# SyncE holds the bulk transfers until x's first pair has landed; x's third pair ahead of the query weights; the high key products split off and put first

**Profiler page.** One profiled execution on the slowest core, in us unless ns is written; L12 is line 12 of the kernel. 1 busy time (PEld: TensorE's weight loads), 2 busy tenths in 40 slices (PEclk: granted clock), 3 DMA queues, 4 the chain that ended last, 5 costly groups with the idle time before them and its releaser, 6 DMA issues.

```text
span 79.3 us, 1730 instructions; the slowest of 8 cores (78.5 to 79.3 us)
## 1 busy us (share of the span) xinstructions
PE 72.8 (92%) x633; PEld 59.1 (75%) x633; DVE 52.3 (66%) x129; ACT 49.5 (62%) x104; POOL 42.4 (53%) x45
## 2 busy tenths in 40 slices
PE   3998599899999989999999999999999999999930
PEld 1333486688978977997897896799979898898810
DVE  0094496989577996939849849575929639872260
ACT  4203459197682999799699399679969676312010
POOL 3048367629999209953933913997199306225000
PEclk9999999999999999999999999999999999999999
DMA  0987999999999999999961000000000000000001
GB/s 8 305 123 261 287 339 324 323 319 314 345 311 331 306 331 352 356 347 283 304 249 46 0 0 0 0 0 8 0 0 8 0 0 0 8 0 0 0 0 66
DMA packets 4439, 12.40 MB, mean 156 GB/s; under 512 B 496, under 2 KB 976, under 8 KB 4432
## 3 DMA queue, kind: packets, MB, share of 16 engines
q1 hardware_dynamic: 4288, 12.16, 48.4%
q10 hardware_dynamic: 144, 0.15, 0.6%
HBM read 12.17 MB, written 0.13 MB: 155 GB/s over the span
## 4 chain that ended last, share of the span: by engine, by line
PE 73%; DVE 8%; DMA 8%; POOL 3%; SPq 2%; issue 1%; ACT 0%; DVEq 0%; POOLq 0%
PE ps L491 12%; PE ps L438 11%; PE ps L343 9%; DMA probs<-xk 8%; PE ps L344 8%; PE ps L345 8%; PE ps L455 6%; PE ps L482 5%; PE ps L505 3%; DVE probs L748 3%; PE ps L389 2%; PE ps L399 2%; PE ps L393 2%; POOL ln_t L854 2%; DVE probs L692 2%
## 5 line engine op out<-in xcount | busy, mean ns | idle before, releaser
L884 POOL TENSOR_TENSOR up_lo<-up_w,up_hi 128x704 fp32r<-128x704 f32 x16 | 27.0, 1702 | 17.8 <-ACT up_hi L648 17.8
L735 DVE TENSOR_REDUCE negmax<-ps 128x1 f32<-128x1024 f32 (+3 forms) x12 | 12.0, 1042 | 4.7 <-PE ps L443 4.7
L491 PE MATMUL ps<-down_w,hid_t 128*128 128x256 f32 (+1 forms) x50 | 12.3, 381 | 0.0
L648 ACT ACTIVATE up_hi<-up_w 128x704 fp32r<-128x704 f32 x16 | 12.1, 789 | 0.0
L343 PE MATMUL ps<-up_hi,xo_hi 128*128 128x352 f32 x32 | 11.3, 354 | 0.0
L345 PE MATMUL ps<-up_hi,xo_lo 128*128 128x352 f32 x32 | 10.3, 323 | 0.0
L344 PE MATMUL ps<-up_lo,xo_hi 128*128 128x352 f32 x32 | 10.3, 321 | 0.0
L491 PEld LDWEIGHTS ps<-down_w,hid_t 128*128 128x128 f32 (+1 forms) x50 | 9.0, 190 | 0.8
L638 ACT ACTIVATE hid_t<-ps 128x384 f32<-128x384 f32 (+1 forms) x9 | 4.1, 457 | 8.3 <-PE ps L482 8.3
L537 PE MATMUL ps<-zeros 128*128 128x512 bf16 x20 | 7.0, 509 | 1.3 <-POOL zeros L845 1.3
L599 ACT ACTIVATE probs<-ps,negmax 128x1024 f32<-128x1024 f32 (+3 forms) x8 | 6.3, 797 | 1.3 <-DVE negmax L735 1.3
(11 more groups left out here) (123 smaller groups left out, 151.0 us busy)
## 6 DMA issues: line engine op xcount, KB each, us to landing
up_w<-w SPq DMA_DIRECT2D x8, 704.0 KB, 16.0
down_w<-w SPq DMA_DIRECT2D x6, 384.0 KB, 16.9
probs<-xk SPq DMA_DIRECT2D x3, 256.0 KB, 6.7
down_w<-w SPq DMA_DIRECT2D x3, 256.0 KB, 12.6
up_w<-w SPq DMA_DIRECT2D x2, 352.0 KB, 8.0
x<-xk SPq DMA_DIRECT2D x1, 256.0 KB, 3.0
wraw<-wk SPq DMA_DIRECT2D x1, 256.0 KB, 5.9
wraw<-wq SPq DMA_DIRECT2D x1, 256.0 KB, 6.8
```

The source lines that it names most:

```text
L491: last = nc.tensor.matmul(bank(B_ACC, E), hid_t[0:m, u % 2, n], down_w[0:m, CHUNK0[u] + n], start=u == 0 and n == 0, stop=m == LAST)
L648: nc.scalar.activation(up_hi[:, u % 2, e], up_w[:, u % SLOTS, e], ACT.Copy).then_inc(s_uphi, 1)
L735: nc.vector.tensor_reduce(negmax[:, c, n[0]:n[-1] + 1], scored(s, c), axis=X, op=ALU.max, negate=True).then_inc(s_max, 1)
L884: pool.tensor_tensor(out=up_lo[:, u % 2, e], in0=up_w[:, u % SLOTS, e], in1=up_hi[:, u % 2, e].bitcast(F32), op=ALU.subtract).then_inc(s_u ...
```

**Starting point.**

- time, median of 3 runs: 81.56 us (81.46 to 81.83)
- the profiled execution's own time: 81.42 us
- its span (slowest core): 79.3 us; the cores lie between 78.5 and 79.3
- PE busy: 72.8 us (92%)
- DVE, ACT, POOL busy: 52.3, 49.5, 42.4 us
- granted TensorE clock: 1.0 (0.997 on cores 3 and 7)
- DMA: 12.40 MB, nearly all of it in the first 44 us

**Computes.**

```python
# x: (1, 1024, 256), all float32
xn = layernorm(x)                                   # no gain, no bias
q, k, v = xn @ Wq, xn @ Wk, xn @ Wv                 # 8 heads, two halves of 16, values of 32
a1 = softmax(causal(q1 @ k1.T / 4)); a2 = softmax(causal(q2 @ k2.T / 4))
o = a1 @ v - lam * (a2 @ v)                         # lam from four vectors of 16
s = (rms_norm_by_head(o) * g * (1 - LAMBDA_INIT)) @ Wo
w = top4_of_16(sigmoid(xn @ gate_w.T) + bias)       # within the 2 best of 4 groups, normalised
y = sum_e w_e * ((silu(xn @ w1[e]) * (xn @ w3[e])) @ w2[e])
z = (silu(xn @ sw1) * (xn @ sw3)) @ sw2             # shared expert, width 352
out = x + s * silu(y + z)
```

**Change tried.** Four things are done together. SyncE waits for the arrival of x's first pair after it has issued x, Wk and Wq, so that unit 0's weights and all that follows are issued behind that wait; and x's third pair is issued ahead of Wq. The high-by-high product of the keys becomes a part of its own (keys_high), which for the first chunk comes ahead of unit 0 and of tiles 4 to 7. Wk's high part is made on DVE instead of ACT. The banks of the first tile, the logits, the zeros and the transposes are moved so that this order is possible, and the four lists of order are written anew, also behind the first stage.

```diff
...
-B_T, B_UP, B_ACC = 4, 5, 7
-B_KEYS = {(0, 0): 4, (0, 1): 0, (1, 0): 1, (1, 1): 2}
+B_OWN, B_T, B_UP, B_ACC = 3, 4, 5, 7
+B_KEYS = {(0, 0): 4, (0, 1): 3, (1, 0): 1, (1, 1): 2}
+B_XT = ((0, 1), (2, 0))
...
 ORDER = {
     "pe": listed("""
-        zeros 0, zeros 1, zeros 2, zeros 3, x_transposed 0, zeros 4, zeros 5, queries, x_transposed 1, x_transposed 2, zeros 6, x_transposed
-        3, logits, up 0 0, up 0 1, x_transposed 4, x_transposed 5, x_transposed 6, x_transposed 7, keys 0 0, keys 0 1, keys 1 0, keys 1 1,
-        values_in 0, scores 0, hidden_t 0, up 1 0, values_in 1, up 1 1, values_in 2, scores 1, hidden_t 1, up 2 0, down 0, transpose 0 0, up
...
+        zeros 0, zeros 1, zeros 2, zeros 3, x_transposed 0, zeros 4, zeros 5, zeros 6, logits, x_transposed 1, x_transposed 2, x_transposed
+        3, queries, keys_high 0 0, keys_high 0 1, up 0 0, x_transposed 4, up 0 1, x_transposed 5, x_transposed 6, x_transposed 7, keys 0 0,
+        keys 0 1, keys_high 1 0, keys_high 1 1, keys 1 0, keys 1 1, hidden_t 0, values_in 0, up 1 0, scores 0, up 1 1, values_in 1,
...
     "act": listed("""
-        own, normalise 1, own_keys, queries, lambda, x_transposed 0, logits, normalise 5, wk_parts, normalise 7, x_transposed 1, wv_parts,
-        tanh 0, keys 0 0, split_up 1 0, keys 0 1, keys 1 0, keys 1 1, split_up 1 1, split_up 2 0, values_in 0, hidden_t 0, exponentials 0 0,
...
+        lambda, own, normalise 1, own_keys, logits, x_transposed 0, normalise 5, normalise 7, queries, wv_parts, x_transposed 1, tanh 0,
+        keys 0 0, split_up 1 0, keys 0 1, keys 1 0, split_up 1 1, keys 1 1, hidden_t 0, split_up 2 0, split_up 2 1, split_up 3 0, values_in
...
     "dve": listed("""
-        stats 0, lambda_dots, stats 1, root 0, normalise 3, stats 2, queries, stats 3, root 2, own, root 3, own_keys, normalise 6,
-        x_transposed 0, route_scores, route_groups, x_transposed 1, lambda, keys 0 0, keys 0 1, keys 1 0, keys 1 1, hidden 0, maxima 0 0,
...
+        stats 0, lambda_dots, stats 1, root 0, wk_parts, own, normalise 3, stats 2, stats 3, root 2, x_transposed 0, root 3, normalise 6,
+        route_scores, lambda, own_keys, x_transposed 1, queries, hidden 0, keys 0 0, keys 0 1, keys 1 0, keys 1 1, route_groups,
...
     "pool": listed("""
-        root 0, normalise 0, root 1, normalise 2, root 2, normalise 4, root 3, wk_lo, bf_masks, wv_lo, split_up 1 0, set_apart 3, set_apart
...
+        root 0, normalise 0, root 1, normalise 2, wk_lo, root 2, normalise 4, root 3, wv_lo, bf_masks, set_apart 3, split_up 1 0, split_up 1
...
             sp.dma_start(xn[:, 2:4], xk[1]).then_inc(d_x[1], 16)
             sp.dma_start(wraw[:, 1], wk).then_inc(d_wk, 16)
+            sp.dma_start(xn[:, 4:6], xk[2]).then_inc(d_x[2], 16)
             sp.dma_start(wraw[:, 0], wq).then_inc(d_wq, 16)
-            sp.dma_start(xn[:, 4:6], xk[2]).then_inc(d_x[2], 16)
             sp.dma_start(xn[:, 6:8], xk[3]).then_inc(d_x[3], 16)
+            sp.wait_ge(d_x[0], 16)
...
+            def keys_high(ch, g):
+                dims = slice(g * P, (g + 1) * P)
+                pe.wait_ge(s_wkhi, 1)
+                pe.wait_ge(s_placedhi, 1)
+                if (ch, g) == (0, 1):
+                    pe.wait_ge(s_xolo, 1)
+                if (ch, g) == (1, 0):
+                    pe.wait_ge(s_xlo, KH)
+                if (ch, g) == (1, 1):
+                    pe.wait_ge(s_xlo, KH + 1)
+                for kh in range(KH):
+                    pe.wait_ge(s_xhi, KH * ch + kh + 1)
+                    nc.tensor.matmul(bank(B_KEYS[ch, g]), wk_hi[:, kh, dims], by_chunk(xn_hi, kh, ch), start=kh == 0, stop=False)
 
             def keys(ch, g):
                 dims = slice(g * P, (g + 1) * P)
-                into = bank(B_KEYS[ch, g])
-                first = (ch, g) == (0, 0)
-                if first:
-                    pe.wait_ge(s_xolo, 1)
-                    pe.wait_ge(s_placedhi, 1)
-                pe.wait_ge(s_wkhi, 1)
-                if (ch, g) in ((0, 1), (1, 0)):
-                    pe.wait_ge(s_xlo, KH)
-                if (ch, g) == (1, 0):
-                    pe.wait_ge(s_xhi, 2 * KH)
-                if (ch, g) == (1, 1):
-                    pe.wait_ge(s_xlo, 2 * KH)
+                pe.wait_ge(s_wklo, 1)
                 for kh in range(KH):
-                    if first:
-                        pe.wait_ge(s_xhi, kh + 1)
-                    nc.tensor.matmul(into, wk_hi[:, kh, dims], by_chunk(xn_hi, kh, ch), start=kh == 0, stop=False)
+                    nc.tensor.matmul(bank(B_KEYS[ch, g]), wk_lo[:, kh, dims], by_chunk(xn_hi, kh, ch), start=False, stop=False)
+                pe.wait_ge(s_placedlo, 1)
                 for kh in range(KH):
-                    if first and kh == 0:
-                        pe.wait_ge(s_wklo, 1)
-                    nc.tensor.matmul(into, wk_lo[:, kh, dims], by_chunk(xn_hi, kh, ch), start=False, stop=False)
-                for kh in range(KH):
-                    if g == 0:
-                        pe.wait_ge(s_xlo, KH * ch + kh + 1)
-                    if first and kh == 0:
-                        pe.wait_ge(s_placedlo, 1)
-                    last = nc.tensor.matmul(into, wk_hi[:, kh, dims], by_chunk(xn_lo, kh, ch), start=False, stop=kh == KH - 1)
+                    pe.wait_ge(s_xlo, KH * ch + kh + 1)
+                    last = nc.tensor.matmul(bank(B_KEYS[ch, g]), wk_hi[:, kh, dims], by_chunk(xn_lo, kh, ch), start=False, stop=kh == KH - 1)
                 last.then_inc(s_k, 1)
...
-                    nc.tensor.matmul(bank(B_UP + 1), zeros[:, 0:P], zeros[:, :], start=True, stop=True)
+                    nc.tensor.matmul(bank(B_UP), zeros[:, 0:P], zeros[:, :], start=True, stop=True)
...
-            def wk_parts():
-                act.wait_ge(d_wk, 16)
-                nc.scalar.activation(wk_hi[:, :, :], wraw[:, 1], ACT.Copy).then_inc(s_wkhi, 1)
...
+            def wk_parts():
+                dve.wait_ge(d_wk, 16)
+                nc.vector.tensor_copy(wk_hi[:, :, :], wraw[:, 1]).then_inc(s_wkhi, 1)
...
```

More of the change, by code:

```diff
@@ L120 @@
     "pe": listed("""
-        zeros 0, zeros 1, zeros 2, zeros 3, x_transposed 0, zeros 4, zeros 5, queries, x_transposed 1, x_transposed 2, zeros 6, x_transposed
-        3, logits, up 0 0, up 0 1, x_transposed 4, x_transposed 5, x_transposed 6, x_transposed 7, keys 0 0, keys 0 1, keys 1 0, keys 1 1,
-        values_in 0, scores 0, hidden_t 0, up 1 0, values_in 1, up 1 1, values_in 2, scores 1, hidden_t 1, up 2 0, down 0, transpose 0 0, up
-        2 1, down 1, transpose 0 1, scores 2, hidden_t 2, up 3 0, up 3 1, transpose 1 0, down 2, transpose 1 1, scores 3, hidden_t 3, up 4
@@ new lines @@
+        3, queries, keys_high 0 0, keys_high 0 1, up 0 0, x_transposed 4, up 0 1, x_transposed 5, x_transposed 6, x_transposed 7, keys 0 0,
+        keys 0 1, keys_high 1 0, keys_high 1 1, keys 1 0, keys 1 1, hidden_t 0, values_in 0, up 1 0, scores 0, up 1 1, values_in 1,
+        values_in 2, up 2 0, up 2 1, hidden_t 1, scores 1, transpose 0 0, up 3 0, values_in 3, up 3 1, down 0, transpose 0 1, scores 2,
+        hidden_t 2, up 4 0, up 4 1, transpose 1 0, down 1, transpose 1 1, scores 3, hidden_t 3, down 2, transpose 2 0, up 5 0, up 5 1,
@@ L129 @@
+        transpose 2 1, scores 4, transpose 3 0, up 6 0, hidden_t 4, up 6 1, down 3, transpose 3 1, down 4, hidden_t 5, weighted_sum 0 0,
+        scores 5, transpose 4 0, weighted_sum 0 1, up 7 0, up 7 1, transpose 4 1, down 5, transpose 5 0, up 8 0, hidden_t 6, weighted_sum 1
+        0, weighted_sum 1 1, up 8 1, variance, hidden_t 7, down 6, hidden_t 8, down 7, spread, down 8, output 0, output 1
     """),
     "act": listed("""
-        own, normalise 1, own_keys, queries, lambda, x_transposed 0, logits, normalise 5, wk_parts, normalise 7, x_transposed 1, wv_parts,
@@ L132 @@
-        tanh 0, keys 0 0, split_up 1 0, keys 0 1, keys 1 0, keys 1 1, split_up 1 1, split_up 2 0, values_in 0, hidden_t 0, exponentials 0 0,
-        exponentials 0 1, tanh 1, values_in 1, split_up 2 1, split_up 3 0, split_up 3 1, values_in 2, hidden_t 1, exponentials 1 0,
-        exponentials 1 1, tanh 2, transpose 0 0, split_up 4 0, transpose 0 1, split_up 4 1, hidden_t 2, exponentials 2 0, exponentials 2 1,
-        transpose 1 0, tanh 3, split_up 5 0, transpose 1 1, hidden_t 3, exponentials 3 0, exponentials 3 1, transpose 2 0, tanh 4, split_up
@@ L136 @@
-        5 1, transpose 2 1, split_up 6 0, split_up 6 1, hidden_t 4, exponentials 4 0, transpose 3 0, tanh 5, exponentials 4 1, values_in 3,
-        split_up 7 0, split_up 7 1, transpose 3 1, split_up 8 0, hidden_t 5, tanh 6, exponentials 5 0, exponentials 5 1, transpose 4 0,
-        hidden_t 6, tanh 7, transpose 4 1, split_up 8 1, transpose 5 0, hidden_t 7, tanh 8 0, tanh 8 1, hidden_t 8
+        lambda, own, normalise 1, own_keys, logits, x_transposed 0, normalise 5, normalise 7, queries, wv_parts, x_transposed 1, tanh 0,
@@ new lines @@
```

(55 more changed lines are left out.)

**Predicted.** The prediction took TensorE as full from 15.4 us on, so only earlier work up to the keys counts: 0.92 plus about 0.3 us gained, 0.15 us taken off, giving 80.5 us, range 79.6 to 81.7.

**After the run.** The kernel now needs 0.74% more time.

| | before | changed |
|---|---|---|
| time, median of 14 runs | 81.47 us | 82.20 us |
| ratio to before | | 1.0074, 95% interval 1.0049 to 1.0099 |

The change made the kernel slower by 0.7%, where 80.5 us had been forecast. Executions in which cores ran at a clearly lower granted clock, six of the seven of the kernel before beside the first four experiments among them, are kept out of the ratios.

What follows compares the result with a forecast made beforehand.

Steps and rivals of the forecast that it cites:

- later parts of the lists move little as long as TensorE stays full: Behind 15.4 us TensorE is busy 14.29 of 14.60 us, so the change is worth only what comes earlier up to the keys.
- The gain in front, 1.2 us: Up to the keys, TensorE gets through the same work 1.2 us earlier: 0.92 plus about 0.3 us.
- 0.92 us for the high products taken out: First key chunk: its two high products, 0.47 and 0.45 us, move in front and are already done.
- 0.3 us for an earlier start of the rest: After the high products move, the remaining key products start near 15.3 us instead of 15.61.
- Queries were to begin with the arrival of Wq, at 9.3 us: First stage: queries start at about 9.3 us; logits, transposes of tiles 1 to 3 and zeros are done while TensorE waits.
- the sum had 5.98 us: TensorE's work from 9.3 us: queries 1.13, high products 0.92, unit 0 2.61, two transposes' groups of 0.66 us.
- The 0.15 us for the later issue of unit 0's weights: Estimated deduction of 0.15 us because SyncE now waits for x's first pair before issuing unit 0.
- The other side: Unit 0's weights come late and TensorE waits for scores or hidden values, eating the 1.2 us: 82.0 us; slower, chance 0.12.

Runs made afterwards that it cites:

- the first four experiments: Four kernels on a lower-clock chip: old lists behind keys, 83.02 us; kernel before with new lists, 82.99; no SyncE wait, 82.50; router's operations moved ahead, 87.87.

**Why the prediction was wrong.**

**The cause.** The changed list of VectorE puts the router's ten small operations between the keys' low parts and the first maxima. There they run beside GpSimd's work, which has no gap: products of 0.61 us that set queries apart, and splits of weights of 1.7 us. They are held up by it and take 4.8 us instead of the 2.2 that they took with GpSimd idle; the last one, of 16 columns, took 1.80 us instead of 0.24. The maxima start 2.0 us after the scores, unit 1's hidden values come late, and TensorE stands still for 1.17 to 1.23 us near 28 us on every core. From the first scores to the second it took 9.61 us on the core looked at. With GpSimd alone changed, so that it waited for the end of these operations and set queries apart later, and nothing moved on the other engines, that took 7.98 us and the kernel 80.46 us, a ratio to before of 0.983 (0.980 to 0.986), where the changed kernel has 1.0074. The stretch from the last key product to the end fell from 60.1 to 58.4 us.

What happens is seen in the ends. In one variant, a one-column operation of 1.60 us ended at 31.10 us, GpSimd's split at 31.09; in another, one of four columns ended at 15.73, GpSimd's at 15.71. The Trainium skill, page "SBUF — State Buffer", section "Who interferes with whom", says that VectorE and GpSimd share a pair of SBUF ports as an exclusive lock, for VectorE's instructions with two SBUF inputs and for copies, casts and tensor_scalar in their two-port modes, and that tensor_reduce never contends. The trace agrees: a tensor_reduce of 16 columns that began amid an instruction of GpSimd took 0.17 us, the tensor_scalar two instructions later 1.80 us. The hold can outlast one instruction of GpSimd. With the ten operations moved to where GpSimd had a gap, the one-column operation behind the first scores was held for 1.6 us on four cores and for 6.0 to 6.2 us on the other four, there until GpSimd's next gap.

**The step that failed: later parts of the lists move little as long as TensorE stays full.** TensorE's fullness before was taken as a property of the work; it was one of that order. Over 14.60 us on one core its busy time fell from 14.30 to 13.43 us. The other engines' lists were not priced at all: VectorE and GpSimd were busy 12.2 and 9.1 us in that stretch, and after the change 13.5 and 13.5, so that they overlapped nearly everywhere. With the lists behind the keys put back, all but the place of the router's first four operations, the kernel took 81.60 us beside 82.45.

**The gain in front, 1.2 us: right in kind, too large.** The last key product came 0.8 us earlier over seven cores, 0.4 to 1.6 us. The forecast added 0.92 us for the high products taken out and 0.3 us for an earlier start of the rest. The first came: from the first key product behind unit 0 to the last one it took 4.2 us instead of 5.1 on average. The second did not: that first product began at 15.2 us instead of 15.1. The forecast had set its 15.3 against 15.61, which the chain of waits gives for the slowest core; on the timeline of that core the product began at 15.37.

Two errors met in that start. Queries were to begin with the arrival of Wq, at 9.3 us, with everything before them done in the meantime. They began at 9.4 to 10.8 us on cores at full clock, where they had begun at 8.0 to 9.0: the list now has products on zeros, logits and three tiles' transposes in front of them, and queries follow the first tile's transpose by 2.6 to 3.3 us. Before, only two cores had waited for Wq, and the forecast read one of these; after, on most cores nothing waits for it. Against that, from queries to the low products the sum had 5.98 us, of which 5.06 were needed on one core, as rows of successive matmuls overlap. That the two nearly cancel is luck.

**The 0.15 us for the later issue of unit 0's weights.** An estimate with nothing behind it: SyncE's wait puts that issue off by 0.7 us on average, and without the wait the kernel took 82.57 us beside 82.45.

**The other side.** The forecast's strongest way to a slower kernel, 82.0 us, named late weights of unit 0 and waits for scores or hidden values. The second is what came, close to the time given; the first played no part. Its chance of 0.12 was too low for a change that rewrites all four lists.

**What stays open.** TensorE's wait of 1.2 us is part of the 1.7 us that came back; the rest was not taken apart, and neither was the share of each of the two edits on GpSimd. The order of the transfers was not tried alone. Why a hold ended with one instruction of GpSimd on four cores and went on over the next four on others is not shown. That the new order behind the keys is itself no worse than the old is supported by 58.4 us against 58.75 before, but the two were read on different chips.

**What to carry to other kernels.**

When a list of work is rearranged, lay the timelines of VectorE and GpSimd over each other: a chain of small dependent operations beside GpSimd's instructions can take twice its time (4.8 for 2.2 us here), and the busy shares hide it, since a held operation counts as busy. A row whose time does not fit its columns is the sign to look for. Moving the chain to a gap of GpSimd only handed the hold to the next small operation, up to 6.2 us for one column. A semaphore that kept GpSimd idle for 1.8 us gave back more than that put off.

**What the runs showed of the hardware.**

- The same VectorE instruction on one column took 0.22 us with GpSimd idle, 0.70 us in the changed kernel, and 1.6 us or 6.0 to 6.2 us in the variant with the router's operations moved, each time ending within 0.1 us of the end of an instruction of GpSimd. MAX8, tensor_reduce and reciprocal beside GpSimd kept their 0.16 to 0.19 us.
- On one core of the changed kernel x's first pair was taken up only at 5.75 us. TensorE was busy 0.93 of 3.00 us, and then its granted clock was 0.55 for 3 us, near the lower of its two levels (1.2 and 2.4 GHz); the keys came at 22.35 us and the core ended at 82.7. Core 7; the granted clock is the third figure from the end:

```profile
6.00:9.00 3.00, 0.93 (x6) 0.35 (x5) 2.83 (x15) 0.20 (x1) 1.76 (x4) 1.00 0.94 293
9.00:12.00 3.00, 3.00 (x12) 1.66 (x11) 2.06 (x9) 1.45 (x4) 2.72 (x5) 0.55 0.97 278
```

- A long hold cost more than the wait. On core 0 of the variant with the router's operations moved, TensorE waited 5.2 us for the held operation, where it waited 0.8 us on core 2. Then its granted clock was 0.50, the lower of its two levels, from 37 to 42 us, while it was busy throughout. From the last key product to the end it took 65.8 us, on core 2 59.5. Core 0:

```profile
30.00:35.00 5.00, 1.70 (x12) 1.44 (x10) 5.00 (x1) 2.50 (x5) 5.00 (x5) 1.00 1.02 359
...
37.00:42.00 5.00, 5.00 (x22) 3.86 (x23) 2.88 (x5) 0.82 (x2) 0.00 (x0) 0.50 0.70 239
```

- On one chip variants of the kernel had a granted clock of 0.81 from about 20 to 35 us on four cores, between the two levels. The kernel before took 83.10 us there against 81.47, and the verdict turned: the changed kernel without SyncE's wait had a ratio of 0.988 to before there, though at full clock it took 82.57 us where the changed kernel took 82.45. Two orders of work can change places with the clock.
